# Reciprocal roots with one iteration less, both in one call; the query remainder subtracted on GpSimd

**Profile.** The page is one execution under the profiler, slowest core; times in us unless marked ns, Lnnn a source line. Parts: engine busy times, 40 slices in busy tenths (PEclk is TensorE's granted clock), DMA queues, the critical chain, the costliest instruction groups (busy, mean ns, idle before and its releaser), DMA issues.

```text
span 1842.9 us, 25539 instructions
## 1 busy us (share of the span) xinstructions
PE 1768.2 (96%) x9460; PEld 873.0 (47%) x9460; DVE 1254.0 (68%) x3010; ACT 684.5 (37%) x1049; POOL 225.3 (12%) x185
## 2 busy tenths in 40 slices
PE   6888999999999999999999999999999999999997
PEld 3443444444444444444444445666665444444443
DVE  7787886767768767777888676787755454545342
ACT  3324332222322322233223354554644434444442
POOL 1010000000101000010001000302122030303011
PEclk9998999999999999999999999999999999999998
DMA  7005342331343323323313357645773464555541
GB/s 278 24 23 148 69 98 69 71 79 35 80 115 69 63 59 67 75 66 67 77 38 69 103 172 200 165 133 156 211 156 109 120 161 115 156 125 144 133 124 23
DMA packets 283994, 195.60 MB, mean 106 GB/s; under 512 B 191378, under 2 KB 238114, under 8 KB 283614
## 3 DMA queue, kind: packets, MB, share of 16 engines
q1 hardware_dynamic: 276702, 177.18, 36.2%
q0 software_dynamic: 7168, 16.78, 4.8%
HBM read 120.52 MB, written 27.26 MB: 80 GB/s over the span
## 4 chain that ended last, share of the span: by engine, by line
PE 77%; DVE 18%; ACT 2%; issue 2%; DMA 1%; POOL 0%; SPq 0%; POOLq 0%; ACTq 0%; DVEq 0%
PE ph L1778 31%; PE py L1813 30%; PE pa L1778 13%; DVE sb_hreg L1616 1%; DVE sb_wp L1381 1%; DVE sb_nwt L1234 1%; DVE sb_nwt L1232 1%; DVE sb_qreg L1272 1%; DVE sb_nwt L1263 1%; DVE sb_nwt L1236 1%; PE py L1778 1%; PE pa L1910 1%; DVE sb_qb_xh L1330 1%; PE py L1971 1%; DVE sb_qb_xh L1328 1%
## 5 line engine op out<-in xcount | busy, mean ns | idle before, releaser
L1813 PE MATMUL py<-sb_w,sb_hreg 128*128 128x512 f16 x2412 | 557.0, 380 | 11.8 <-DVE sb_hreg L1616 11.8
L1778 PE MATMUL ph<-sb_arena,sb_w 128*128 128x512 f16 (+1 forms) x2664 | 562.1, 361 | 1.5 <-DVE sb_wp L1714 1.5
L1616 DVE SCALAR_TENSOR_TENSOR sb_hreg<-sb_hreg 128x512 f16<-128x512 f32 (+1 forms) x304 | 197.7, 650 | 368.5 <-ACT sb_hreg L1172 367.2
L1778 PEld LDWEIGHTS ph<-sb_arena,sb_w 128*128 128x128 f16 x2664 | 259.5, 98 | 271.2 <-issue 2.2
L1813 PEld LDWEIGHTS py<-sb_w,sb_hreg 128*128 128x128 f16 x2412 | 233.2, 98 | 287.8 <-DVE sb_hreg L1616 17.4
L1167 ACT ACTIVATE sb_hreg<-ph,sb_b1m 128x256 f32<-128x256 f32 (+1 forms) x176 | 100.3, 570 | 364.1 <-PE ph L1778 364.0
L1163 ACT ACTIVATE sb_hreg<-ph,sb_b1d 128x512 f32<-128x512 f32 x128 | 87.5, 684 | 283.1 <-PE ph L1778 282.9
L1172 ACT ACTIVATE sb_hreg<-sb_hreg 128x512 f16<-128x512 f32 (+1 forms) x304 | 170.9, 562 | 9.6
L1778 PE MATMUL pa<-sb_wq_wp,sb_xT 128*128 128x512 f16 x768 | 171.3, 379 | 3.2 <-DVE sb_xT L1257 2.5
L1778 PE MATMUL pa<-sb_wq_wp,sb_qreg 128*128 128x512 f16 x672 | 149.6, 379 | 1.3 <-DMA sb_qreg<-sb_wp 1.0
L1813 PE MATMUL py<-sb_wq_wp,sb_hreg 128*128 128x512 f16 x564 | 133.0, 379 | 3.2 <-DVE sb_hreg L1616 3.2
(11 more groups left out here) (261 smaller groups left out, 1643.4 us busy)
## 6 DMA issues: line engine op xcount, KB each, us to landing
sb_wp<-in_L_ffn_W_dram SPq DMA_DIRECT2D x150, 512.0 KB, 4.4
sb_xin<-in_x_dram SPq DMA_DIRECT2D x32, 256.0 KB, 2.7
out_dram<-sb_arena SPq DMA_DIRECT2D x32, 256.0 KB, 2.2
z_scratch<-sb_z SPq DMA_DIRECT2D x29, 256.0 KB, 2.3
sb_z<-in_L_xattn_w_dram SPq DMA_DIRECT2D x12, 256.0 KB, 3.4
sb_rows<-in_L_ffn_b_dram SPq DMA_DIRECT2D x11, 256.0 KB, 5.2
sb_arena<-in_L_xattn_wk_dram SPq DMA_DIRECT2D x4, 512.0 KB, 8.3
sb_arena<-in_L_xattn_wv_dram SPq DMA_DIRECT2D x4, 512.0 KB, 9.7
```

The source lines that it names most:

```text
L1616: STT(hT[:, i, 1, 0:N], gf[:, i, 0:N], HS, hT[:, i, 0, 0:N], ALU.mult, ALU.subtract).then_inc(h_split, 1)
L1778: x = mm(out, lhs(a, k), rhs(b, k), start=(k == 0 and i == 0), stop=(k == n - 1 and i == 2))
L1813: x = mm(py[:, q, :], hT[:, s % 2, a, j * P:(j + 1) * P], w_of(b), start=(s == 0 and i == 0), stop=(s == FT - 1 and i == 2))
```

**Starting point.**

| | us |
|---|---|
| median of 3 runs | 1841.16 |
| lowest and highest | 1840.22, 1842.8 |
| the profiled execution's own time | 1844.58 |
| its span in the trace | 1842.9 |
| TensorE busy in it | 1768.2 |
| VectorE busy in it | 1254.0 |
| GpSimd busy in it | 225.3 |

**Computes.**

```
Qn, Kn = layernorm(layernorm(x)), layernorm(ctx)         # with gains and biases
q, k, v = Qn @ wq, Kn @ wk, Kn @ wv                      # 16 heads of 64
attn = l2norm(q) @ l2norm(k).T ; out = attn @ v          # no softmax
x1 = layernorm(x) + out @ wo + bo
xa = x1 + gelu(layernorm(x1) @ w1 + b1) @ w2 + b2
x  = x + tanh(g_xattn) * xa
z  = layernorm(x)
gates = softmax(z @ Wg.T) per token; each of 8 experts takes its 256 best tokens of a batch
x  = x + tanh(g_ffn) * (gate * expert(z)) at those tokens
```

**Change tried.** It has four parts.

1. Each reciprocal root uses two refinements instead of three, with other constants and a second refinement of higher order: eight instructions for ten in `rsqrt`, six for seven in `norm_attention`.
2. `both_norms` replaces `x_stats` with `norm_stats`, and `pair_stats`: the root of the variance and the combined root for the second layer norm are taken in one call of twice the width.
3. `q_part` moves from VectorE's list to GpSimd's. VectorE waits before it overwrites QREG for the next tile until GpSimd has subtracted (`q_lo`).
4. The order: in `FRONT`, u0 stands ahead of B1, W10 and W11 ahead of w1 and f3, and n0 behind G3; in the dense phases the events N and Q of tile 2 come one slot later, behind `d` of tile 1.

```diff
-         "m0 m1 D0 E0 A1 N2 W0 W1 r0 r1 W2 W3 B1 W4 W5 W6 W7 C1 F0 D1 E1 A2 N3 u0 f0 Q2 B2 C2 F1 G0 D2 E2 A3 m2 f1 Q3 B3 C3 F2 G1 "
-         "D3 E3 m3 f2 w0 W8 W9 F3 G2 w1 f3 n0 W10 W11 W12 W13 W14 W15 G3 w2 w3 w4 w5 a0 r2 r3")
+         "m0 m1 D0 E0 A1 N2 W0 W1 r0 r1 W2 W3 u0 B1 W4 W5 W6 W7 C1 F0 D1 E1 A2 N3 f0 Q2 B2 C2 F1 G0 D2 E2 A3 m2 f1 Q3 B3 C3 F2 G1 "
+         "D3 E3 m3 f2 w0 W8 W9 F3 G2 W10 W11 w1 f3 W12 W13 W14 W15 G3 n0 w2 w3 w4 w5 a0 r2 r3")
...
-                    put(b + off, ("N", g + 1, j + 1), ("Q", g + 1, j + 1))
+                    put(b + off + (j == 1), ("N", g + 1, j + 1), ("Q", g + 1, j + 1))
...
+            def q_part(c, j):
+
+                n = 4 * (c - 1) + j
+                pool.wait_ge(q_hi, n + 1)
+                pool.tensor_tensor(q_parts[:, INNER:2 * INNER], QREG[:, 0:INNER], q_parts[:, 0:INNER],
+                                   ALU.subtract).then_inc(q_lo, 1)
...
-                for k in range(3):
+                for k in range(2):
                     ch.wait()
                     ch(TT(w, y, y, ALU.mult))
                     ch.wait()
-                    ch(STT(w, w, -0.5, a, ALU.mult, ALU.mult))
+                    ch(STT(w, w, -RSQRT_K, a, ALU.mult, ALU.mult))
                     ch.wait()
-                    ch(STT(out if k == 2 else y, w, 1.5, y, ALU.add, ALU.mult))
+                    if k == 0:
+                        ch(STT(y, w, RSQRT_C, y, ALU.add, ALU.mult))
+                ch(STT(w, w, RSQRT_B1, w, ALU.add, ALU.mult))
+                ch.wait()
...
+                ch(STT(out, w, RSQRT_B2, y, ALU.add, ALU.mult))
...
+            def both_norms(a, b):
+
+                n = b - a
+                ch.wait()
+                ch(TS(nwt[:, 0, 0:n], mv[:, a:b, 1], EPS, None, ALU.add))
+                ch(TS(nwt[:, 0, n:2 * n], mv[:, a:b, 1], (1.0 + EPS) / (XS * XS), EPS * EPS / (XS * XS), ALU.mult,
+                      ALU.add))
+                rsqrt(2 * n, stat[:, 1:3, a:b])
...
                     if name == "C":
+                        if 4 * i[0] + i[1] > 4:
+                            v.wait_ge(q_lo, 4 * i[0] + i[1] - 4)
```

More of the change, by code:

```diff
@@ L33 @@
 P = 128
-RSQRT_MAGIC = 1597463007.0
+RSQRT_MAGIC = 1595932665.0
+RSQRT_C0, RSQRT_C1 = 0.703952253 * 2.38924456, 0.703952253
+RSQRT_S = (0.375 / RSQRT_C1 ** 2) ** (1.0 / 7.0)
+RSQRT_K, RSQRT_C = RSQRT_S * RSQRT_C1, RSQRT_S * RSQRT_C0
+RSQRT_M = RSQRT_K * RSQRT_S ** 2
+RSQRT_B1, RSQRT_B2 = RSQRT_M * 10.0 / 3.0, 5.0 * RSQRT_M ** 2
 EPS = 1e-5
@@ L1027, in event @@
                     x1_affine(*i)
+                elif name == "d":
+                    q_part(*i)
                 elif name == "gather":
@@ L1355, in norm_attention @@
                 ch(TS(a, mv2[:, 1:2], EPS, 1.0 / (XS * XS), ALU.add, ALU.mult))
-                ch(TS(a2, mv2[:, 1:2], EPS, -0.5 / (XS * XS), ALU.add, ALU.mult))
+                ch(TS(a2, mv2[:, 1:2], EPS, -RSQRT_K / (XS * XS), ALU.add, ALU.mult))
                 ch.wait()
                 ch(TS(y.bitcast(I32), a.bitcast(I32), -0.5, RSQRT_MAGIC, ALU.mult, ALU.add))
-                for k in range(3):
-                    ch.wait()
-                    ch(TS(w, y, a2, y, ALU.mult, ALU.mult))
-                    ch.wait()
-                    ch(TS(stat[:, 7, 0:1] if k == 2 else y, w, 1.5, y, ALU.add, ALU.mult))
+                ch.wait()
+                ch(TS(w, y, a2, y, ALU.mult, ALU.mult))
+                ch.wait()
+                ch(TS(y, w, RSQRT_C, y, ALU.add, ALU.mult))
+                ch.wait()
+                ch(TS(w, y, a2, y, ALU.mult, ALU.mult))
+                ch.wait()
+                ch(TS(w, w, RSQRT_B1, w, ALU.add, ALU.mult))
+                ch.wait()
+                ch(TS(stat[:, 7, 0:1], w, RSQRT_B2, y, ALU.add, ALU.mult))
                 ch.wait()
@@ L1375, in x_part @@
                 TT(x_parts[:, D:2 * D], xh, x_parts[:, 0:D], ALU.subtract).then_inc(x_lo, 1)
-            def q_part(c, j):
-                n = 4 * (c - 1) + j
-                v.wait_ge(q_hi, n + 1)
-                TT(q_parts[:, INNER:2 * INNER], QREG[:, 0:INNER], q_parts[:, 0:INNER], ALU.subtract).then_inc(q_lo, 1)
             def xn_part(c, j):
@@ L1544, in event @@
                 elif name == "u":
-                    pair_stats(i[1])
-                elif name == "S":
-                    x_stats()
-                elif name == "s":
-                    norm_stats()
+                    both_norms(2 * i[1], 2 * i[1] + 2)
                 elif name == "N":
@@ L1603, in event @@
                     x_part(*i)
-                elif name == "d":
-                    q_part(*i)
                 elif name == "g":
@@ L1723, in _ @@
                         row_stats(e[1], j)
-                    x_stats()
-                    norm_stats()
+                    ch.wait()
+                    for j in range(4):
+                        ch(v.bn_aggr(mv[:, j, :], st[:, j, :]))
+                    both_norms(0, 4)
                     if e[1] == 0:
```

30 lines of the change are left out of this document (2 added, 28 removed).

**Outcome.** The edit saved 0.58% of the run time.

The changed kernel takes 1832.29 us (median of 6 runs, 1829.87 to 1832.66), the kernel before in the same session 1842.14 (6 runs, 1840.22 to 1846.47): ratio 0.9942, 95% interval 0.993 to 0.9954. Forecast were 1830 us and faster. The profiled execution took 1832.13 us with a span of 1830.4, 12.5 less than the span before.

The account below looks back on a forecast made before the run. TensorE, busy 1768.2 of 1842.9 us, was taken as the bound, with VectorE behind its prologue waits. Prologue gains of 9.4 and 3.9 us less 2 us in the dense part made 11.3 us: predicted 1830 us, range 1821 to 1841.

Parts of the forecast that it names:

- The sum: Whole kernel: 13.3 us gained in the prologue, 2 us lost in the dense part, 11.3 us faster in all.
- First stall: Prologue, TensorE's 5.6 us wait for tile 2's query: query 6.9 us sooner, full clock, B3 9.4 us sooner.
- Second stall: Prologue, TensorE's 6.6 us wait for a product remainder: the new order brings the first down product 3.9 us more.
- n0's addition: Prologue: n0's GpSimd addition of 1.26 us now falls on w2 to w5 and costs VectorE 1.1 us.
- The moved subtraction: Dense chunks: 28 GpSimd subtractions of 2.4 us each; six chunks 0.5 us slower, the seventh gives 1 back.
- split_hidden's wait: Dense chunk, tile 1: TensorE's 1.20 us wait ahead of the next down product goes.
- The 2 us of loss: Dense part: six chunks each 0.5 us slower, the seventh giving 1 us back, together +2 us.
- The price of the path: Dense part, three of four tiles without slack in seven chunks: each 0.1 us of slower GpSimd subtraction costs 2.1 us.
- The rival at 1820 us: Dense part: GpSimd subtracts in 1.3 to 1.8 us, the 1.2 us waits go, 21 us gained; chance 0.1.
- VectorE's busy time: Whole kernel: VectorE near 1150 us busy, with 28 subtractions of 1.23 us removed from it.

Follow-up runs that it names:

- the move alone: Kernel before with only the query subtraction moved to GpSimd and the later slot of N and Q, old roots and prologue order: 1858.39 us, ratio 1.0085.
- the roots alone: Kernel before with only the shorter roots and both roots in one call, old orders, subtraction on VectorE: 1824.36 us, ratio 0.9904.
- ordinary transfers, VectorE subtracting: Changed kernel with all 148 transposing transfers replaced by ordinary ones (output not the reference's) and the subtraction back on VectorE: 1815.9 us, ratio 0.9856.
- the order alone: Kernel before with only its prologue order changed, old roots, subtraction on VectorE: 1837.85 us, ratio 0.9971.
- The doubled subtraction: Changed kernel with ordinary instead of transposing transfers and GpSimd's subtraction done twice in a row: 1854.07 us, ratio 1.0059.
- the halves: Changed kernel with ordinary instead of transposing transfers and GpSimd's subtraction issued as two instructions of 512 columns: 1817.89 us, ratio 0.9859.
- roots and order without the move: Changed kernel with the subtraction back on VectorE and no wait at C; roots, orders and slots stay changed: 1816.51 us, ratio 0.9858.

**Why the prediction was right, and where it was not.**

**The sum.** Forecast were 13.3 us from the prologue and 2 lost in the dense part, 11.3 in all. The traces show 11.5 (160.4 to 148.9) and 1.4 gained (1026.7 to 1025.3), less 0.4 in the expert phases: 12.5. The medians differ by 9.85, since the profiled execution of the kernel before took 1844.58 us, 2.4 above the median of that session, and that of the changed kernel stood at its median. The trace of the move alone, with the old prologue, has its first down product at 158.0 instead of 160.4, so some 2.4 of the 11.5 us can be that one execution: its two hidden products took 5.34 us instead of 7.03, its m2 2.07 instead of 3.44. The total came out closer than its terms: the prologue gave 1.8 us less than forecast (4.2 less with the 158.0), the dense part 3.4 us more, and that the two errors have opposite signs is luck.

**First stall.** The query of tile 2 was forecast ready at 103.0 and was at 103.56 (L1292 begins at 102.27, 1.29 us), and the wait went. B3 was forecast at 106.9 and began at 108.63. Of the 1.7 us about 1.05 are B2's clock: it ran at 7.03 us instead of 5.34, at granted clock 0.75 over 91.9 to 98.8 us, after 2.15 us idle, and from its start to B3's are 16.66 us, where a trace of the same order with B2 at the full level has 15.61 (ordinary transfers, VectorE subtracting). The rest goes to a query 0.5 us late and a step from the transposes to B3 of 4.2 us for 3.8. The prediction looked for the lower clock only behind the wait it removed. In the trace of the roots alone, after the same 2.15 us, B2 took 5.34: full clock there holds in one trace and not in another.

**Second stall.** Forecast gain from B3 on 3.9 us, measured 3.9 (B3 at 116.18 to the down product at 160.40 is 44.2 before; 108.63 to 148.94 is 40.3 after). That it agrees is in part luck. In the trace of the move alone, which has the old prologue, the same stretch is 42.6 us (115.46 to 158.03), and with the roots alone, in the old order, 42.3: there the two hidden products took 5.34 us and not 7.03. Against these the new order gives some 2 us. From the trace of the move alone:

```profile
115.46 5.34 PE L1781 MATMUL pa<-sb_wq_wp,sb_xT 128*128 128x512 f16 x24
...
152.82 5.34 PE L1781 MATMUL ph<-sb_arena,sb_w 128*128 128x512 f16 x24 [1.46 <-DVE sb_wp L1717]
158.03 2.76 PE L1816 MATMUL py<-sb_w,sb_hreg 128*128 128x512 f16 x12
```

The prediction held the gain to be the same whether the hidden products took 5.2 or 7.03 us. In the old order it is not: from their start to the down product are 6.87 us with the slow ones and 5.21 with the fast ones. Its own times also give 160.40 - 156.65 = 3.75 and not 3.9.

VectorE's arrival at split_hidden, forecast at 156.0 - 9.4 = 146.6, was at 148.22: the 1.7 us of above carried through. n0's addition held a weight remainder for 1.06 us, 1.1 forecast. The two hidden products took 8.28 us, for which 5.2 to 7.03 were taken; they ended at 149.09, with VectorE's split_hidden (148.88), and cost nothing further.

**The moved subtraction.** 2.4 us was taken, 2.13 measured (2.57 with a VectorE instruction beside it; mean of the 28, 2.26). In the phase that the prediction worked through, the forecast waits at F0, F1 and F2 were 0.4 to 0.9, 0.3 and 0.7, measured 0.49, 0.33 and 0.32; split_hidden's wait went as said. Their sum of 1.14 us is below the 1.4 to 1.9 forecast, as the shorter subtraction would have it. But the first two phases have 2.7 and 2.3 us, and the mean of the first six is 1.6, inside the forecast. The 2 us of loss did not come because of what stands against it: the first six phases had waited 8.1 us before and not 6 x 1.2 = 7.2, and the seventh gave back 1.6 us and not 1. In idle time the dense part is thus 0.5 us better than before; the other 0.9 of the 1.4 us gained are TensorE's busy time (1011.8 to 1010.9), less than the 1.5 us by which the order alone shortened the dense part without changing it. The Trainium skill (GPSIMD Engine Reference, Elementwise — side-by-side cycle accounting) has 2.6 cycles an element, from which the prediction worked out an estimate of 2.2 us and dispatch. The 2.13 us measured are nearer to it than to my 2.4.

**The price of the path.** 2.1 us for each 0.1 us was forecast. The doubled subtraction cost 1.7 us for 2.2 to 2.5 more in each of 21 tiles, the halves nothing that can be told: right in place, and about right in size once the slack is used, but wrong as a straight line from zero.

**What the prediction did not ask.** It compared the waits of the changed kernel with those before and found them nearly equal. It never priced the parts against each other, and so did not say that roots and order without the move would be some 16 us faster than all together. The traces of the single parts show it; the numbers for it (0.73 us less on the path, 1.2 more for the subtraction) stood in the prediction. The rival at 1820 us, with a subtraction of 1.3 to 1.8 us on GpSimd, was false in its condition, but it alone priced what a short subtraction is worth: 21 us in all, where VectorE's 1.23 us give 26.5.

**VectorE's busy time.** Forecast 1150 us, measured 1204.6. The move took 28 x 1.23 = 34.4 us of work from VectorE and still left it 12.0 us busier than the kernel without it (1192.6): by this difference some 46 us more are instructions that sit held, beside GpSimd's 63.3 us of subtractions. The prediction had seen that the two exclude each other, but counted what leaves VectorE and not what is held there in its place. The Trainium skill (SBUF — State Buffer, SBUF: two separate sides) has the loser of the shared port pair blocked for the whole instruction; the rows of L1395, L1605 and L1324 above agree: they end with the subtraction or their own length behind it, and the profile books the time as busy.

**Open.** In the medians VectorE's subtraction is worth 15.8 us, in the profiled executions 11.7: that one was the slowest of its four (1821.74, the others 1815.92 to 1817.03), and from the first down product of its expert phases to the end of the span it is 2.5 us longer than the changed kernel, which takes back part of the 14.0 us. Why is not shown. Nor is it shown why the kernel with the new order and slots is 7.9 us faster than with the roots alone, when the traces differ by 1.9 us each in prologue and dense part. The profiled execution of the roots alone was the fastest of its four (1822.06), that of the other the slowest, so the traces can show little of it; and of the 1.9 us in the prologue 1.5 stand at 48 us, ahead of the first change of order.

**What to carry to other kernels.**

When work is moved to a slower engine to relieve a busy one, compare the whole chain of the moved step up to the product that waits for it, not the engines' busy shares: here 0.9 us more in a chain with less slack than that in three of four tiles cost 16 us, and with 1.4 us less in the transfer behind it the same move cost 1.7 at most. When a change has several parts, price each alone as well as the sum, since an even balance can hide a gain and a loss ten times as large. Read the waits of all stages that are alike and not of one: here one phase showed 1.1 us and the mean was 1.6. In a hand-written order, an event that must wait goes behind all work of its engine that need not.

**What the runs showed of the hardware.**

- GpSimd's two-input subtraction from float32 to 16 bits: 2.132 us for 128 x 1024 and 1.158 for 128 x 512, a straight line through which has 0.18 us fixed; its float32 addition of 128 x 512 took 1.27.
- A VectorE TENSOR_SCALAR of four columns with one input was held for 2.09 us to the end of GpSimd's instruction, just as the two-input ones; it took 0.157 where GpSimd did not subtract.
- TensorE's granted clock in the prologue differs between executions of like work. After 2.01 to 2.15 us idle, B2 ran at the full level (5.34 us) in the kernel before, with each of roots, order and move alone, and in three with ordinary transfers, and in part at the lower one (6.96 to 7.03 us) in the changed kernel, with VectorE's subtraction, and in four with ordinary transfers. After 1.50 us idle B3 ran at the lower one once, at a granted clock of 0.76. The idle time alone does not decide it, and up to 1.7 us of a comparison of two traces is this.
